# Normed activations turned by way of memory and 32x32 blocks, instead of by TensorE, in a transformer layer on one core

## The chip, the cores and the metric

The kernel runs on one core of a Trainium2 chip. The metric is the device time of one execution in microseconds (us). Engines: PE is TensorE, DVE is VectorE, ACT is ScalarE, POOL is GpSimd, SP is SyncE, which here issues every transfer.

## The reference, cut to what matters

```python
x = L0_attn_x                                   # (8, 512, 256) float32
h = layernorm(x)                                # rows of 256: (x - mean) / sqrt(var + 1e-5)
q, k, v = h @ Wq.T, h @ Wk.T, h @ Wv.T          # 16 heads of 16
w = sigmoid(q @ k.T / 4); w = w / (w.sum(-1) + 1e-6)
x = x + (w @ v) @ Wo.T
h = layernorm(x)
score = h @ w_router                            # the 384 of 512 rows with the highest score per batch
h[chosen rows] = gelu(h[chosen rows] @ w_block) # the others pass through
out = x + h
```

## The kernel before

There are eight batches of 512 rows of 256, and each batch is held as `[128, 4, 256]` (row `s*128 + p` on partition p). The projections contract over the 256 columns, so they need the normed x with its columns on the partitions: `xn_t[:, part, i, :]`, where i is the half of the columns and `part` is 0 for the float32r rounding of the value and 1 for the rest (`product` multiplies in three passes over such parts).

The program is a pipeline of steps. Step b, for b from -1 to 8, works on three batches at once: the attention of batch b, the projections of batch b+1, and all that comes behind the attention of batch b-1 (output projection, second norm, router, block, gelu). Steps 2 to 5 are one loop body. Each engine has its own instruction list, and semaphores are the only order between them. Every order below is written out by hand.

On PE a step has eight quads. A quad runs two score units, one weighted sum (`weighted_sum`, for the quad before), two more score units, and then the jobs that `QUAD_JOBS` gives to it. There `qk` are the four projections for q and k, `v` those for v, `y` the output projection, `nt` the turning of the normed x (eight transposes of 128x128 by `transposes`, four for each of i = 0, 1), `xt` the same for the second norm, `sc` the router scores as a row, `h` the block. The last number is the batch, relative to the step. So quad 2 does `y` 1 of batch b-1 and then `nt` 0 and 1 of batch b+1, and quad 3 ends with `qk` 0 of batch b+1, the first reader of the new `xn_t`.

On ACT a quad is four sigmoids of 128x1024 (`sigmoid`, L765), each of which must be done before the score unit two behind it may start, and behind them the copies that fit the quad (`behind`): `hi_part` (L740) takes `nt` from PSUM and writes the rounded part.

The order of DVE in a step b, where it matters here:

```text
stats_1(b+1)                                   (L882 to L899; POOL then raises to -1/2, L1374)
normalise(b-1, 3), split_rest(b, 2), (b, 3), set_values(b)
norm_1(b+1)                                    (L905, four instructions, writes xn)
stats_2(b-1, 0), normalise(b, 0), stats_2(b-1, 1)
lo_part nt 0, lo_part nt 1 of batch b+1        (L950: PSUM minus the rounded part)
norm_2(b-1), router(b-1), split_rest(b+1, 0), ...
... gelu(b-1, 0), take_values(b+1, 0), gelu(b-1, 1), take_values(b+1, 1)
```

`stats_2` first adds `y` to x1 (`residual`, L1038). `normalise` starts with a transpose of the weighted sums from PSUM (L998), which frees `ps_o` for PE.

POOL does `inverse_root` (L1374, a 128x4 power) for both norms, the rest part of the turned attention (L1379), and base and output sums (L1386, L1390, L1399).

SP's list in a step b: `spill` of `split` 2 and 3 of batch b to memory (`qk_parts`, L355, 512 KB each), `stack` back into `qk_st` for the head pairs 4 to 7 (L384, eight transfers onto 16 or 32 partitions, 1.5 MB), the load of x of batch b+2 (once xn of b+1 is written), then `spill` 0 and 1 and `stack` for batch b+1, the load of x1, and two output stores of batch b-1, which wait for POOL.

Of the kernel before, what the change touches and what calls it, by code (L numbers as in the profile page):

```python
# [26 lines left out]
P = 128  # L27
# [43 lines left out]
JOBS = [(quad, kind, i, m % MISC_BANKS, off) for m, (quad, kind, i, off) in enumerate(JOB_LIST)]  # L71
BANK = {(kind, i): bank for _, kind, i, bank, _ in JOBS}
assert len(JOBS) % MISC_BANKS == 0

# [19 lines left out]
def jobs_of(step):  # L94

    if not isinstance(step, int):
        return JOBS
    early = [job for job in JOBS if job[1] == "qk" and job[4] == 0]
    ahead = [job for job in JOBS if job[4] == 1]
# [39 lines left out]
def layer(nc, x, wq_t, wk_t, wv_t, wo_t, w_router, w_block, out):  # L139
    parts = nc.dram_tensor("qk_parts", (4 * PARTS + 2, P, S), F32, kind="Internal").ap()  # L140
    x_d = x.rearrange("b (s p) h -> b p s h", p=P)
    out_d = out.rearrange("b (s p) h -> b p s h", p=P)

    with ExitStack() as ctx:
# [13 lines left out]
        xn = sb("xn", [P, TC, H])  # L158
        xn_t = sb("xn_t", [P, 2, HC, S], F32R)
# [55 lines left out]
        turned = sem("turned")  # L215
        spilled = [sem(f"spilled{i}") for i in range(2)]
# [119 lines left out]
        def _(sp):  # L336
# [52 lines left out]

            def values(b, on):  # L390
# [15 lines left out]
                if on[2]:  # L406
                    value["normed"] = nth(b + 1, 1)
                if on[0] and not (isinstance(b, int) and b == 0):
# [326 lines left out]
        def _(act):  # L735
# [5 lines left out]

            def take_scores(b):
# [75 lines left out]
            def behind(b, on, r):  # L818
# [9 lines left out]
                if r == 2 and is_last(b):  # L828
                    half_hi_attention(0)
                for quad, kind, i, _, off in jobs_of(b):  # L830
# [48 lines left out]
        def _(dve):  # L879
# [40 lines left out]
            def norm_1(b, first):  # L920
                if not first:
                    dve.wait_ge(ready["nt"], nth(b - 1, 2, 1))
                row_norm(b, x_in, mean1, rstd1, rstd1_done, xn, ln1_done)
# [339 lines left out]
            def step(b, on):  # L1263
# [7 lines left out]
                early = isinstance(b, int) and b < 1  # L1271
                if on[1] and not early:
                    stats_1(b + 1)
# [8 lines left out]
                if on[1] and not early:  # L1282
                    norm_1(b + 1, False)
# [6 lines left out]
                if on[1] and not first:  # L1290
# [38 lines left out]
                if first:  # L1329
                    norm_1(1, False)  # L1330
# [16 lines left out]
            norm_1(0, True)  # L1347
# [11 lines left out]
        def _(pool):  # L1359
# [89 lines left out]
            def step(b, on):  # L1449
# [6 lines left out]
                if on[1]:  # L1456
                    inverse_root(b + 1, ve1, rstd1, stats1_done, rstd1_done)
# [9 lines left out]
                if on[-1]:  # L1467
                    output(b - 1, 1)

# [30 lines left out]
```

## Time and profile before

| | |
|---|---|
| median of 3 runs | 389.74 us (389.57 to 390.17) |
| profiled execution, its own time | 389.2 us |
| its span | 387.2 us |
| PE busy | 369.7 us, 95% |
| ACT busy | 314.6 us, 81% |
| DVE busy | 280.0 us, 72% |
| POOL busy | 91.2 us, 24% |
| transfers | 54.98 MB in 30,520 packets, 61% of the 16 DMA engines' time |
| granted PE clock | 9 tenths or more of full speed nearly throughout |

The profile is one execution on the chip. A "line" L476 is line 476 of the kernel. A step of the loop lasts 43.5 us: the transposes of quad 2 stand in the chain at 207.83, 251.31 and 294.78 us. Times in the views are from the start of the span.

### The profile page before, as it was taken

The page shows a single profiled execution, that of the slowest core. Times are in us where ns is not written, and L with a number is a line of the kernel's source. Part 1 is how long each engine was busy: PE and PEld are TensorE (multiplying, and loading weights), DVE is VectorE, ACT ScalarE, POOL GpSimd, SP SyncE. Part 2 cuts the span into 40 slices and gives each one's busy share as a digit, 9 for nine tenths or more (in the row PEclk, how much of TensorE's full clock was granted, in tenths as well). Part 3 has the DMA queues.
Part 4 walks back from the last instruction along what each step waited for, and adds up shares of the span by engine and source line. Part 5 has one row for each costly group of instructions (what it writes and reads, how often), then busy time and mean ns, then how long its engine had stood idle before and what let it go on. Part 6 is the DMA issues. An engine that isn't in the chain of part 4 may idle for free.

```text
span 387.2 us, 8028 instructions
## 1 busy us (share of the span) xinstructions
PE 369.7 (95%) x2766; PEld 214.5 (55%) x2766; DVE 280.0 (72%) x876; ACT 314.6 (81%) x389; POOL 91.2 (24%) x87
## 2 busy tenths in 40 slices
PE   5999999999999999999999999999999999998963
PEld 5864444546555465546555465545555466666563
DVE  4973435588768796588768796588767794587986
ACT  4377988889988998889988998889988996888812
POOL 4010011111721063111721063111721062110235
PEclk9999999999999999999999999999999999999988
DMA  6477577693949484784929486784939286800002
GB/s 203 163 183 145 137 163 164 139 186 101 184 155 172 136 163 130 196 183 113 212 109 176 134 150 135 199 180 114 207 115 158 106 163 226 160 7 2 3 27 81
DMA packets 30520, 54.98 MB, mean 142 GB/s; under 512 B 3168, under 2 KB 16352, under 8 KB 30496
## 3 DMA queue, kind: packets, MB, share of 16 engines
q1 hardware_dynamic: 30496, 54.67, 61.3%
q8 instruction: 14, 0.23, 0.3%
q14 instruction: 10, 0.08, 0.1%
HBM read 33.69 MB, written 20.97 MB: 141 GB/s over the span
## 4 chain that ended last, share of the span: by engine, by line
PE 86%; DVE 4%; ACT 4%; issue 2%; POOL 2%; DVEq 0%; POOLq 0%; ACTq 0%
PE ps_m L476 30%; PE ps_o L567 25%; PE ps_s L544 18%; ACT pr L765 4%; PE ps_m L461 3%; PE ps_o L616 3%; PE ps_s L594 2%; PE ps_s L476 1%; PE ps_m L521 1%; DVE stats L882 1%; PE ps_m L628 1%; PE ps_o L470 1%; DVE higher L1179 0%; POOL v_x L1364 0%; PE ps_m L639 0%
## 5 line engine op out<-in xcount | busy, mean ns | idle before, releaser
L765 ACT ACTIVATE pr<-ps_s 128x1024 f32<-128x1024 f32 x256 | 249.0, 1030 | 35.0 <-PE ps_s L544 30.3
L567 PE MATMUL ps_o<-pr,v_x 128*32 128x512 f32 x896 | 107.7, 598 | 0.3 <-DVE v_in L1024 0.2
L544 PE MATMUL ps_s<-qk_st 48*128 48x512 f32 x448 | 84.4, 451 | 0.9 <-ACT pr L765 0.8
L544 PEld LDWEIGHTS ps_s<-qk_st 48*128 48x128 f32 x448 | 36.3, 184 | 63.1 <-ACT pr L765 48.9
L567 PEld LDWEIGHTS ps_o<-pr,v_x 128*32 128x32 f32 x896 | 23.4, 109 | 50.6 <-issue 49.6
L1379 POOL TENSOR_TENSOR att_t<-att,att_t 128x512 fp32r<-128x512 f32 x14 | 18.1, 1292 | 130.5 <-ACT att_t L758 130.5
L1374 POOL TENSOR_TENSOR rstd<-ve,minus_half 128x4 f32<-128x4 f32 x15 | 15.8, 1050 | 126.7 <-DVE ve L899 126.7
L998 DVE STREAM_TRANSPOSE o_x<-ps_o 128x512 f32<-128x512 f32 x28 | 20.1, 717 | 20.1 <-PE ps_o L567 19.9
L956 DVE TENSOR_TENSOR split<-ps_m,split 128x512 fp32r<-128x512 f32 x32 | 22.0, 688 | 16.5 <-ACT split L751 16.4
L476 PE MATMUL ps_m<-wv,xn_t 128*128 128x256 f32 x192 | 26.9, 289 | 0.0
L476 PEld LDWEIGHTS ps_m<-wv,xn_t 128*128 128x128 f32 x192 | 23.6, 188 | 5.7 <-issue 5.7
L950 DVE TENSOR_TENSOR xn_t<-ps_m,xn_t 128x512 fp32r<-128x512 f32 x30 | 19.9, 686 | 9.2 <-ACT xn_t L740 9.2
L476 PE MATMUL ps_m<-xn_t,wq 128*128 128x512 f32 x96 | 26.4, 410 | 0.0
L476 PE MATMUL ps_m<-wb,xn_t 128*128 128x256 f32 x192 | 26.3, 293 | 0.0
L476 PE MATMUL ps_m<-xn_t,wk 128*128 128x512 f32 x96 | 25.8, 403 | 0.0
L476 PEld LDWEIGHTS ps_m<-wb,xn_t 128*128 128x128 f32 x192 | 24.5, 196 | 1.7 <-issue 1.6
L751 ACT CAST split<-ps_m 128x512 fp32r<-128x512 f32 x32 | 19.0, 595 | 7.1 <-PE ps_m L476 7.1
L476 PE MATMUL ps_m<-wo,att_t 128*128 128x256 f32 x168 | 23.8, 290 | 0.0
L476 PEld LDWEIGHTS ps_m<-wo,att_t 128*128 128x128 f32 x168 | 20.9, 188 | 4.5 <-issue 4.3
L1022 DVE COPY v_x<-ps_m 128x256 f32<-128x256 f32 x16 | 6.7, 420 | 22.9 <-PE ps_m L476 22.9
L1038 DVE TENSOR_TENSOR x<-ps_m,x 128x512 f32<-128x512 f32 x14 | 9.7, 692 | 16.3 <-PE ps_m L476 16.3
L476 PEld LDWEIGHTS ps_m<-xn_t,wq 128*128 128x128 f32 x96 | 16.8, 188 | 7.6 <-issue 3.4
(123 smaller groups left out, 497.7 us busy)
## 6 DMA issues: line engine op xcount, KB each, us to landing
qk_st<-qk_parts SPq DMA_DIRECT2D x62, 256.0 KB, 5.9
qk_parts<-split SPq DMA_DIRECT2D x28, 512.0 KB, 2.8
qk_st<-qk_parts SPq DMA_DIRECT2D x62, 128.0 KB, 6.6
out<-y_out SPq DMA_DIRECT2D x16, 256.0 KB, 3.6
x_in<-in_L_attn_x SPq DMA_DIRECT2D x7, 512.0 KB, 9.5
x<-in_L_attn_x SPq DMA_DIRECT2D x7, 512.0 KB, 4.7
qk_parts<-split SPq DMA_DIRECT2D x8, 256.0 KB, 3.2
x_in<-in_L_attn_x SPq DMA_DIRECT2D x2, 256.0 KB, 2.9
```

Source lines behind the costliest of these rows:

```text
L461: mm = nc.tensor.transpose(ps_m[bank][:, s * P:(s + 1) * P], src[:, s, c * P:(c + 1) * P], ident[:, :])
L476: mm = nc.tensor.matmul(ps_out, left(l, c), right(r, c), start=c == 0 and n == 0, stop=c == HC - 1 and n == len(PASSES) - 1)
L544: mm = nc.tensor.matmul(ps_s[:, n % 2, tile * S:(tile + 1) * S], k_st[rows, pair, kc * P:(kc + 1) * P], q_st[rows, pair, :], start=True, s ...
L567: mm = nc.tensor.matmul(ps_o[j * VW:(j + 1) * VW, :], v_x[:, kc, GROUP * g + j, :], pr[:, p, kk, j, :], start=kc == 0, stop=kc == TC - 1)
L616: mm = nc.tensor.matmul(ps_o[j * VW:(j + 1) * VW, 0:Q], v_x[:, kc, GROUP * g + j, :], weights[:, j % 2, j // 2, :], start=kc == 0, stop=kc ...
L751: nc.scalar.copy(split_part(i, 0), ps_m[bank_of("qk", i, b)][:, :]).then_inc(part1, 1)
L765: nc.scalar.activation(pr[:, r % 2, kk, 2 * pair:2 * pair + 2, :].rearrange("p j q -> p (j q)"), ps_s[:, n % 2, :], ACT.Sigmoid, scale=SCA ...
L950: nc.vector.tensor_tensor(dst[:, 1, i, :], ps_m[BANK[kind, i]][:, :], dst[:, 0, i, :].bitcast(F32), ALU.subtract).then_inc(taken[kind], 1)
L956: nc.vector.tensor_tensor(split_part(i, 1), ps_m[bank_of("qk", i, b)][:, :], split_part(i, 0).bitcast(F32), ALU.subtract).then_inc(taken[" ...
L998: nc.vector.transpose(o_x[:, :, :].rearrange("p c w -> p (c w)"), ps_o[:, :]).then_inc(o_turned, 1)
L1374: nc.gpsimd.tensor_tensor(rstd[:, :], ve[:, :], minus_half[:, :], ALU.pow).then_inc(rstd_done, 1)
L1379: nc.gpsimd.tensor_tensor(att_t[:, 1, i, :], att[:, i, :], att_t[:, 0, i, :].bitcast(F32), ALU.subtract).then_inc(att_lo, 1)
```

## The change

For batches 0 and 1 nothing changes in how they are turned. For batches 2 to 7, in steps 1 to 6, the jobs `nt` and their two copies and two subtractions are gone, and this takes their place:

1. DVE writes xn with its columns in another order (`block_norm`), one step ahead: `stats_1(b+2)` and `norm_1(b+2)` now stand at the end of step b, ahead of and behind `take_values(b+1, 1)`, and POOL's `inverse_root(b+2)` behind the last output sum of the step.
2. SP stores xn to memory at the head of its step (512 KB, 4 KB for a partition), waits for the store, and reads it back in four transfers of 128 KB, one onto each 32 partitions, in runs of 256 bytes (64 columns). Only then does it spill and stack.
3. DVE turns the blocks with two 32x32 transposes of 128x512 (`turn_blocks`), where norm_1 stood. They wait for the four transfers.
4. ACT copies the two halves from SBUF to `xn_t` part 0 (`hi_blocks`), at the place of the old copies but no longer behind a PE job.
5. DVE subtracts for part 1 (`lo_blocks`), at the place of the old subtractions. Both inputs are now in SBUF.

```diff
+TURNED = 2
+JOBS = [job for job in EARLY_JOBS if job[1] != "nt"]
...
+            def blocks_to_memory(value):
+                if value["turned"] is not None:
+                    sp.wait_ge(blocks_turned, value["turned"])
+                sp.wait_ge(ln1_done, value["normed"])
+                sp.dma_start(xn_d, xn[:, :, :]).then_inc(blocks_out, 16)
+            def blocks_from_memory(value):
+                sp.wait_ge(blocks_out, value["written"])
+                by_row = xn_d.rearrange("(q j) t h -> j t q h", j=BLOCK)
+                for g in range(P // BLOCK):
+                    width = HC * BLOCK
+                    sp.dma_start(xn_b[g * BLOCK:(g + 1) * BLOCK, :, :].rearrange("j (t q) w -> j t q w", t=TC),
+                                 by_row[:, :, :, g * width:(g + 1) * width]).then_inc(blocks_in, 16)
...
+                if "written" in value:
+                    blocks_to_memory(value)
                 if on[0] and not (isinstance(b, int) and b == 0):
+                    if "written" in value:
+                        blocks_from_memory(value)
                     spill(value, 2)
                     spill(value, 3)
                     stack(value, 1)
...
+            def hi_blocks(b, i):
+                act.wait_ge(blocks_turned, nth(b - TURNED, 2, 1))
+                act.wait_ge(ready["qk"], nth(b - 1, 4, 3))
+                nc.scalar.copy(xn_t[:, 0, i, :].rearrange("p (s j) -> p s j", j=BLOCK), xn_c[:, :, i, :]
+                               ).then_inc(hi["nt"], 1)
...
+            def block_norm(b):
+                dve.wait_ge(rstd1_done, nth(b, 1))
+                for s in range(TC):
+                    op = nc.vector.tensor_scalar(xn[:, s, :].rearrange("p (g c i) -> p c g i", c=HC, i=BLOCK),
+                                                 x_in[:, s, :].rearrange("p (c g i) -> p c g i", c=HC, i=BLOCK),
+                                                 mean1[:, s:s + 1], rstd1[:, s:s + 1], ALU.subtract, ALU.mult)
+                op.then_inc(ln1_done, 1)
+            def turn_blocks(b):
+                dve.wait_ge(blocks_in, nth(b - TURNED, 64, 63))
+                if not (isinstance(b, int) and b == TURNED):
+                    dve.wait_ge(hi["nt"], nth(b - 1, 2, 1))
+                for half in range(2):
+                    own = slice(half * BLOCKS // 2, (half + 1) * BLOCKS // 2)
+                    nc.vector.transpose(xn_c[:, own, :, :].rearrange("p s c j -> p (s c j)"),
+                                        xn_b[:, own, :].rearrange("p s w -> p (s w)")).then_inc(blocks_turned, 1)
+            def lo_blocks(b, i):
+                dve.wait_ge(hi["nt"], nth(b, 2, i))
+                nc.vector.tensor_tensor(xn_t[:, 1, i, :].rearrange("p (s j) -> p s j", j=BLOCK), xn_c[:, :, i, :],
+                                        xn_t[:, 0, i, :].bitcast(F32).rearrange("p (s j) -> p s j", j=BLOCK),
+                                        ALU.subtract).then_inc(taken["nt"], 1)
...
-                if on[1] and not early:
-                    stats_1(b + 1)
...
-                if on[1] and not early:
-                    norm_1(b + 1, False)
+                if turning:
+                    turn_blocks(b + 1)
...
+                if turning:
+                    lo_blocks(b + 1, 0)
+                    lo_blocks(b + 1, 1)
+                elif on[1] and not first:
                     lo_part("nt", b + 1, 0, xn_t)
                     lo_part("nt", b + 1, 1, xn_t)
...
                     gelu(b - 1, 1)
+                if on[2] and not first:
+                    stats_1(b + 2)
                 if on[1]:
                     take_values(b + 1, 1)
+                if on[2] and not first:
+                    norm_1(b + 2)
...
                 if on[-1]:
                     output(b - 1, 1)
+                if on[2] and not (isinstance(b, int) and b == -1):
+                    inverse_root(b + 2, ve1, rstd1, stats1_done, rstd1_done)
```

## Rows read from the trace of the kernel before

**Rows 1.** Page, part 4: the chain that ended last, by engine.

```profile
PE 86%; DVE 4%; ACT 4%; issue 2%; POOL 2%; DVEq 0%; POOLq 0%; ACTq 0%
```

**Rows 2.** Busy time of each engine over one full step (windows view).

```profile
207.80:251.30 43.50, 43.50 (x311) 23.72 (x310) 33.44 (x102) 38.38 (x48) 11.83 (x10) 1.00 0.72 156
```

**Rows 3.** The chain from 251 us on (start, length, what).

```profile
251.31 0.87 PE ps_m L461 x8
...
255.37 1.58 PE ps_m L476 x6
```

**Rows 4.** Timeline, end of a step; brackets: idle before it, releaser.

```profile
231.96 2.58 POOL L1399 TENSOR_TENSOR y_out<-base,h_out 128x512 f32<-128x512 f32 x2
...
235.54 0.42 DVE L1022 COPY v_x<-ps_m 128x256 f32<-128x256 f32 x1 [2.46 <-PE ps_m L476]
...
236.22 1.40 DVE L882 BATCH_NORM_STATS2 stats<-x_in 128x6 f32<-128x256 f32 x4
...
238.59 1.02 POOL L1374 TENSOR_TENSOR rstd<-ve,minus_half 128x4 f32<-128x4 f32 x1 [4.05 <-DVE ve L899]
...
243.33 1.37 DVE L905 TENSOR_SCALAR xn<-x_in,mean,rstd 128x256 f32<-128x256 f32 x4
```

**Rows 5.** Timeline of the next step, up to the first projection of its successor.

```profile
246.63 0.69 DVE L1038 TENSOR_TENSOR x<-ps_m,x 128x512 f32<-128x512 f32 x1 [1.92 <-PE ps_m L476]
...
249.09 0.72 DVE L998 STREAM_TRANSPOSE o_x<-ps_o 128x512 f32<-128x512 f32 x1 [0.99 <-PE ps_o L567]
...
251.35 0.69 DVE L1038 TENSOR_TENSOR x<-ps_m,x 128x512 f32<-128x512 f32 x1 [0.58 <-PE ps_m L476]
251.79 1.07 ACT L740 CAST xn_t<-ps_m 128x512 fp32r<-128x512 f32 x2 [0.34 <-PE ps_m L461]
...
252.75 1.96 ACT L765 ACTIVATE pr<-ps_s 128x1024 f32<-128x1024 f32 x2
...
253.67 1.29 DVE L950 TENSOR_TENSOR xn_t<-ps_m,xn_t 128x512 fp32r<-128x512 f32 x2
253.81 1.01 POOL L1374 TENSOR_TENSOR rstd<-ve,minus_half 128x4 f32<-128x4 f32 x1 [10.68 <-DVE ve L899]
```

**Rows 6.** Durations by line: count, then min/median/max in ns.

```profile
L1011 DVE STREAM_TRANSPOSE att<-att_x x14: 711/711/714, 46.8 to 329.5; 128x512 f32<-128x512 f32 x14
...
L1086 DVE SCALAR_TENSOR_TENSOR base<-xn,passed,x x4: 444/474/1043, 359.4 to 362.7; 128x256 f32<-128x256 f32 x4
```

**Rows 7.** Timeline: VectorE with two SBUF inputs beside GpSimd, twice.

```profile
6.50 0.69 DVE L963 TENSOR_TENSOR wq<-pr,wq 128x512 fp32r<-128x512 f32 x1
6.51 1.56 POOL L1374 TENSOR_TENSOR rstd<-ve,minus_half 128x4 f32<-128x4 f32 x1 [2.81 <-DVE ve L899]
...
359.40 1.43 DVE L1086 SCALAR_TENSOR_TENSOR base<-xn,passed,x 128x256 f32<-128x256 f32 x2
359.82 0.73 POOL L1406 TENSOR_TENSOR att_t<-att,att_t 128x256 fp32r<-128x256 f32 x1 [15.86 <-ACT att_t L790]
```

**Rows 8.** Page, part 6 (KB each, us to landing); windows (last: GB/s).

```profile
qk_parts<-split SPq DMA_DIRECT2D x28, 512.0 KB, 2.8
...
x_in<-in_L_attn_x SPq DMA_DIRECT2D x2, 256.0 KB, 2.9
...
236.00:238.00 2.00, 2.00 (x20) 0.44 (x18) 1.93 (x9) 1.93 (x2) 0.00 (x0) 1.00 1.08 364
245.90:254.90 9.00, 9.00 (x71) 4.78 (x72) 6.43 (x20) 7.51 (x9) 1.01 (x1) 1.00 0.91 159
```

**Rows 9.** SP issues the tiles of pairs 4 to 7, and how long they take.

```profile
245.89 3.60 SPq L384 DMA_DIRECT2D qk_st<-qk_parts  x8
...
qk_st<-qk_parts SPq DMA_DIRECT2D x3, 256.0 KB, 5.3
```

**Rows 10.** Timeline where the first full batch ends (step 0 to step 1).

```profile
64.97 0.72 DVE L998 STREAM_TRANSPOSE o_x<-ps_o 128x512 f32<-128x512 f32 x1
...
67.43 0.62 ACT L758 CAST att_t<-att 128x512 fp32r<-128x512 f32 x1 [0.41 <-DVE att L1011]
```

More of the change, by code:

```diff
@@ L70 @@
 JOB_LIST = [(quad, *job) for quad, jobs in enumerate(QUAD_JOBS) for job in jobs]
-JOBS = [(quad, kind, i, m % MISC_BANKS, off) for m, (quad, kind, i, off) in enumerate(JOB_LIST)]
-BANK = {(kind, i): bank for _, kind, i, bank, _ in JOBS}
-assert len(JOBS) % MISC_BANKS == 0
+EARLY_JOBS = [(quad, kind, i, m % MISC_BANKS, off) for m, (quad, kind, i, off) in enumerate(JOB_LIST)]
+BANK = {(kind, i): bank for _, kind, i, bank, _ in EARLY_JOBS}
+assert len(EARLY_JOBS) % MISC_BANKS == 0
+TURNED = 2
+JOBS = [job for job in EARLY_JOBS if job[1] != "nt"]
 LAST = B - 1
@@ L98, in jobs_of @@
     early = [job for job in JOBS if job[1] == "qk" and job[4] == 0]
-    ahead = [job for job in JOBS if job[4] == 1]
+    ahead = [job for job in EARLY_JOBS if job[4] == 1]
     if step == -1:
@@ L215, in layer @@
         turned = sem("turned")
+        blocks_out = sem("blocks_out")
+        blocks_in = sem("blocks_in")
+        blocks_turned = sem("blocks_turned")
         spilled = [sem(f"spilled{i}") for i in range(2)]
@@ L405, in values @@
                         value["scored", g] = None if first else (m - 1) * UNITS + (g + 1) * UNITS // GROUPS
-                if on[2]:
+                if on[1]:
                     value["normed"] = nth(b + 1, 1)
+                    if not (isinstance(b, int) and b + 1 < TURNED):
+                        first_turned = isinstance(b, int) and b + 1 == TURNED
+                        value["turned"] = None if first_turned else (b + 1 - TURNED) * 2
+                        value["written"] = nth(b + 1 - TURNED, 16, 15)
                 if on[0] and not (isinstance(b, int) and b == 0):
@@ L829, in behind @@
                     half_hi_attention(0)
+                if r == 2 and on[1] and not (isinstance(b, int) and b + 1 < TURNED):
+                    hi_blocks(b + 1, 0)
+                    hi_blocks(b + 1, 1)
                 for quad, kind, i, _, off in jobs_of(b):
@@ L918, in stats_1, with norm_1 @@
                 row_stats(b, stats1, mv1, mean1, ve1, stats1_done)
[L920 to L923, printed above, removed]
+            def norm_1(b):
+                if isinstance(b, int) and b <= TURNED:
+                    if b > 0:
+                        dve.wait_ge(ready["nt"], nth(b - 1, 2, 1))
+                else:
+                    dve.wait_ge(blocks_out, nth(b - 1 - TURNED, 16, 15))
+                if isinstance(b, int) and b < TURNED:
+                    row_norm(b, x_in, mean1, rstd1, rstd1_done, xn, ln1_done)
+                else:
+                    block_norm(b)
+            def block_norm(b):
[18 more added lines that the diff above has]
+                                        ALU.subtract).then_inc(taken["nt"], 1)
             def stats_2(b, i):
@@ L1270, in step @@
                 first = isinstance(b, int) and b == -1
-                early = isinstance(b, int) and b < 1
-                if on[1] and not early:
-                    stats_1(b + 1)
+                turning = on[1] and not (isinstance(b, int) and b + 1 < TURNED)
                 if on[-1]:
@@ L1289, in step @@
                     stats_2(b - 1, 1)
-                if on[1] and not first:
+                if turning:
+                    lo_blocks(b + 1, 0)
+                    lo_blocks(b + 1, 1)
+                elif on[1] and not first:
                     lo_part("nt", b + 1, 0, xn_t)
@@ L1329, in step @@
                 if first:
-                    norm_1(1, False)
+                    norm_1(1)
                 if on[-1]:
                     gelu(b - 1, 1)
+                if on[2] and not first:
+                    stats_1(b + 2)
                 if on[1]:
                     take_values(b + 1, 1)
+                if on[2] and not first:
+                    norm_1(b + 2)
                 if isinstance(b, int) and b == LAST - 1:
@@ L1346, in _ @@
             low_weights(0)
-            norm_1(0, True)
+            norm_1(0)
             low_weights(1)
@@ L1455, in step @@
                     return
-                if on[1]:
-                    inverse_root(b + 1, ve1, rstd1, stats1_done, rstd1_done)
+                if isinstance(b, int) and b == -1:
+                    inverse_root(0, ve1, rstd1, stats1_done, rstd1_done)
+                    inverse_root(1, ve1, rstd1, stats1_done, rstd1_done)
                 if on[-1]:
```

3 lines of the change are left out of this document (added).

## The prediction

> **What bounds the kernel now.** I read the page's chain first. PE is 86% of it [rows 1], so I ask what stands between PE's instructions. The windows view of one full step shows PE busy for all 43.50 us of it, ACT for 38.4 and DVE for 33.4, at a granted clock of 1.00, and transfers at 0.72 of the DMA engines [rows 2]. A loop step is a solid row of PE work, and time comes off only if PE does less and nobody else is late. The chain around the removed work shows its price: eight transposes hold PE for 0.87 us, and the next job that needs the result (`qk` 0) starts at 255.37 [rows 3]. Six steps lose them: at most 6 x 0.87 = 5.2 us. Then I went through the timeline of the step's end and of the quads behind it [rows 4, 5], asking who is late next.
>
> **The removal, and what limits it.** `y` 1 ends where the transposes start, at 251.31 [rows 3]. Without them PE reaches `qk` 0 at 255.37 - 0.87 = 254.50. It must then find `xn_t` complete. DVE gets to the two subtractions only after residual, statistics and the small instructions of `stats_2(b-1, 1)`, and that chain starts at `y` 1, at 251.35, not at the transposes. The subtractions start at 253.67 and take 1.29, so they are done at 254.96 [rows 5]. That order stays, and the 0.69 of a subtraction of 128x512 I take over for SBUF inputs, since L963 with two such inputs took 0.69 too [rows 7]. So `qk` 0 can start at 255.02, with 0.06 for the semaphore: a gain of 0.35 per step, not 0.87. ACT says nearly the same: it idled 0.34 before L740 [rows 5], so it was free at 251.45. Two copies from SBUF at 0.62 [rows 10], overlapping as the old pair did, take 1.1, and two sigmoids 1.96 [rows 5], so 254.51. The second of them frees the score unit ahead of `qk` 0. Two such units lay between the old sigmoids' end (252.75 + 1.96 = 254.71) and 255.37, 0.33 each, so 254.9. PE's 0.87 is cut to 0.35 by two others.
>
> **The subtractions beside POOL.** The old ones read PSUM and SBUF. The new ones read SBUF twice, and POOL's power starts at 253.81, 0.14 after the first [rows 5]. Rows 7 show both halves of what may happen. At 6.50 VectorE's L963 with two SBUF inputs started just ahead of POOL's power: VectorE took its usual 0.69 and POOL took 1.56 instead of 1.01, 0.55 more. At 359.40 two instructions with two SBUF inputs stood back to back, POOL's L1406 came at 359.82 between them, and the pair took 1.43. Of the four of this line the shortest took 0.44 and the longest, this second one, 1.04 [rows 6]. It ended at 360.83, 0.28 after POOL did. So here the first subtraction delays the power to 253.81 + 1.56 = 255.37, and the second waits for it. I let it start 0.15 before POOL's end, as the second of that pair did by its own 0.44, and it ends at 255.37 - 0.15 + 0.69 = 255.91, and `qk` 0 starts at 255.97: 0.60 later than before. That is the upper end. The lower is that POOL needs its input only at its start, for a 128x4 operand: then no wait, and -0.35. I take the upper, because the nearest rows show a wait until POOL's end each time. The power's own delay, 0.55, costs nothing: norm_2 reads it only after the subtractions. norm_2 and the router then end 0.95 later, and PE asks for them in quad 4, a whole quad on.
>
> The Trainium skill, "SBUF — State Buffer", section "Who interferes with whom", has a rule that speaks against this change: a DVE instruction with two SBUF inputs contends with a GpSimd instruction that reads SBUF, and whichever issues first holds the pair for its whole instruction. By that rule the sum is the one with +0.60; without it, the one with -0.35. The two pairs of rows 7 agree with it.
>
> **The way through memory.** First its start. In the old order DVE idles 2.46 us before L1022 at 235.54, waiting for `v` 1 [rows 4]. stats_1 (L882 at 236.22, power of POOL from 238.59, so 2.3 us) fits into it, done at 235.4. POOL's output sums end at 231.96 + 2.58 = 234.54, so the power runs 235.4 to 236.4, behind it norm_1 in 1.37 to 237.8 [rows 4]. The new write pattern I price at nothing: four instructions in 1.37 is the pace of L882's four over the same rows (1.40), so there is no faster mode to lose. So stats and norm are hidden under `v` 1. SP waits for 237.8. The store takes 2.8 us to land [rows 8], and the queue is still busy with the output at 236 to 238 [rows 8]: landed at 240.7. Reading back: x_in of 256 KB takes 2.9 [rows 8]. At 364 GB/s, the rate of 1 KB runs [rows 8], 0.7 of it is data, so 2.2 is fixed. The data part of 512 KB in 2,048 runs of 256 bytes has no row. Bounds: bytes at 159 GB/s, the rate of the stacks, which also land on few partitions [rows 8], give 3.3. Each run costing as much as one of 1 KB (45 ns on each of 16 engines, 128 runs each) gives 5.8. I take 4.0, nearer to the stacks, because the destination has their shape and the runs carry a quarter of a 1 KB run's bytes. So the blocks are in at 240.7 + 2.2 + 4.0 = 246.9.
>
> When are they needed? norm_1 stood at 243.33 and took 1.37 [rows 4]. turn_blocks takes two instructions of 0.71 [rows 6], 1.42, in its place. DVE then had waits of 1.92, 0.99 and 0.58 ahead of L1038, L998 and L1038 [rows 5]. The latest end that still meets the second residual at 251.35 is 246.63 + 0.99 + 0.58 = 248.2, so the blocks must be in by 246.78. At 246.9 DVE, and everything queued behind turn_blocks (both residuals, `normalise(b, 0)`, the subtractions), is 0.1 late. At 3.3 nothing is late, at 5.8 it is 1.9 late. This adds in full to `qk` 0, because the subtractions follow in order.
>
> The Trainium skill, "DMA: Bandwidth & Descriptors", sections "Specifications" and "Why small descriptors are slow", wants at least 512 B for full rate and counts 11 cycles for a 256-byte descriptor where its data needs 8. An estimate by that, 3.3 x 11/8 = 4.5 us, would make DVE 0.6 late instead of 0.1.
>
> SP is also blocked from 237.8 to about 242.5. Four issues at the 0.45 of L384's eight [rows 9] end it. Behind them queue the spills and the stack of pairs 4 to 7, issued at 245.89 before [rows 9]. The spills' 1 MB now follows the blocks: 246.9 + 2.9 at 364 GB/s puts the stack at about 249.8. The fourth of its eight tiles is issued 1.35 later and lands 5.3 after that [rows 9], at 256.4. The score unit that needs it comes behind `qk` 0, at 256.07 + 1.58 = 257.65. That fits with 1.2 to spare, and goes on fitting if the blocks are later, since both move together.
>
> **One gain at the start.** At the end of step 0 the old stats_1 held `normalise(0, 3)` back to 64.97, and ACT then idled 0.41 for the turned attention [rows 10]. With stats_1 moved into an idle stretch that gives 0.35 once.
>
> **Sum.** Six steps x (0.60 + 0.10) - 0.35 = +3.9 us. Against the profiled execution, 389.2 + 3.9 = 393.1. The median of the runs lies 0.5 above that execution, so 389.74 + 3.9 = 393.6.
>
> **The rivals.**
>
> *No wait for POOL, blocks in time (faster).* Six x -0.35 - 0.35 = -2.5, so 387.3. For it: the power reads only 4 elements a partition. Against it: POOL was itself held for 0.55 of the 0.69 that VectorE took, so the two do meet. It decides below a wait of 0.35. Chance 0.21. The full 5.2 + 0.35 = 5.6, 384.2, would need DVE's chain to start earlier, and nothing moves it: 0.03.
>
> *Blocks late.* At 5.8 us of data DVE is 1.9 late: with the wait for POOL 6 x 2.5 - 0.35 = +14.7, 404.4; without it 6 x 1.55 - 0.35 = +9.0, 398.7. For it: 2,048 small runs, a store and a load in series, a margin that is nil by my own sum. Against it: the data rate would have to fall to 90 GB/s. It counts from 0.3 late, +5 us. Chance 0.34.
>
> *The stack late instead.* If the first tiles landed 2.5 us later than I have it, PE would wait 1.3 in each step at quad 4: +8 on the forecast, 401. For it: the room is 1.2 us. Against it: 2.5 us is much beside the 5.3 that a tile takes to land. Chance 0.05.
>
> *The forecast*: 393.6, range 391.5 to 395.5, chance 0.37.
>
> **How the numbers follow.** A measurement tells 0.2%, 0.8 us, from no change. Faster: 0.24 from the first rival and its extreme, and a little of a partial wait, 0.26. Same: a wait for POOL of 0.25 to 0.45, or none with blocks slightly late, 0.10. Slower: the rest, 0.64. The range of all cases: its low end includes the first rival, 387.2; its high end cuts the worst of the late blocks, 402.5.
>
> **What would show it.** After the change: no L461 in steps 1 to 6. The power for the second norm at about 1.56 instead of 1.01, and the second lo_blocks at 1.1 to 1.2 instead of 0.69. PE idle about 1.5 us before `qk` 0 in each of the six steps, released by DVE. turn_blocks released by a transfer, at most some tenths late. A step of 44.2 us instead of 43.5. norm_1 hidden ahead of `normalise(b, 3)`. I am wrong if the subtractions don't stretch, if turn_blocks waits for microseconds, or if PE waits for the stack at quad 4.

## The result and the profile after

| | before | after |
|---|---|---|
| median | 389.57 us (389.32 to 390.17, 5 runs) | 387.36 us (387.26 to 389.27, 5 runs) |
| profiled execution, its span | 387.2 us | 387.5 us |

The ratio is 0.995, with a 95% interval of 0.9928 to 0.9972. The change makes the kernel 2.2 us faster. The prediction said 4 us slower. The time is the one that the first rival gave, 387.3.

The execution in which this first profile was taken was the longest of its kernel, 389.27 us, so its span can't be set against the one of before. A second profile of the same kernel (`after_again` below) took 387.37 us, span 385.6. The two differ in step 1 alone, and I read the steps behind it from the first.

Page, part 4 of the changed kernel: the chain that ended last, by engine.

```profile
PE 79%; DVE 6%; DMA 4%; ACT 4%; issue 3%; POOL 1%; SPq 1%; DVEq 0%; POOLq 0%; ACTq 0%
```

PE has lost 7 points against [rows 1], and DVE and the transfers now stand in the chain. The windows view of one full step has these columns: length, busy time of PE, PE's weight loads, DVE, ACT and POOL with their instructions, granted clock, share of the DMA engines, GB/s.

```profile
169.18:212.35 43.17, 42.90 (x300) 22.98 (x300) 34.80 (x104) 38.27 (x48) 12.24 (x11) 1.00 0.81 185
```

Against [rows 2] the step is 0.33 shorter, PE is busy for 0.60 less, and it now has 0.27 of idle time in it. So not all that PE no longer does comes off the step. The timeline of the changed kernel, end of a step and the next one up to `qk` 0, answers to [rows 4] and [rows 5]:

```profile
190.31 1.39 DVE L927 BATCH_NORM_STATS2 stats<-x_in 128x6 f32<-128x256 f32 x4
...
192.69 1.02 POOL L1456 TENSOR_TENSOR rstd<-ve,minus_half 128x4 f32<-128x4 f32 x1 [0.83 <-DVE ve L944]
...
193.74 1.38 DVE L980 TENSOR_SCALAR xn<-x_in,mean,rstd 128x256 f32<-128x256 f32 x4
...
195.21 0.36 SPq L405 DMA_DIRECT2D xn_blocks<-xn  x1
...
195.97 1.66 PE L510 MATMUL ps_m<-xn_t,wq 128*128 128x512 f32 x6
...
197.87 2.64 SPq L413 DMA_DIRECT2D xn_b<-xn_blocks  x4
...
203.42 1.30 DVE L992 STREAM_TRANSPOSE xn_c<-xn_b 128x512 f32<-128x512 f32 x2 [2.73 <-DMA xn_b<-xn_blocks]
...
205.64 3.60 SPq L394 DMA_DIRECT2D qk_st<-qk_parts  x8
...
206.41 0.72 DVE L1075 STREAM_TRANSPOSE o_x<-ps_o 128x512 f32<-128x512 f32 x1 [0.32 <-PE ps_o L601]
...
208.63 1.14 ACT L781 CAST xn_t<-xn_c 128x512 fp32r<-128x512 f32 x2
208.67 0.69 DVE L1115 TENSOR_TENSOR x<-ps_m,x 128x512 f32<-128x512 f32 x1 [0.58 <-PE ps_m L510]
...
211.01 1.29 DVE L998 TENSOR_TENSOR xn_t<-xn_c,xn_t 128x512 fp32r<-128x512 f32 x2
...
211.08 1.08 PE L578 MATMUL ps_s<-qk_st 48*128 48x512 f32 x4
211.13 1.44 POOL L1456 TENSOR_TENSOR rstd<-ve,minus_half 128x4 f32<-128x4 f32 x1 [10.92 <-DVE ve L944]
211.66 0.19 PEld L578 LDWEIGHTS ps_s<-qk_st 48*128 48x128 f32 x2 [0.40 <-ACT pr L807]
...
212.35 0.95 PE L510 MATMUL ps_m<-xn_t,wq 128*128 128x512 f32 x3 [0.19 <-DVE xn_t L998]
212.60 0.74 DVE L950 TENSOR_SCALAR xn<-x,mean,rstd 128x256 f32<-128x256 f32 x2 [0.30 <-POOL rstd L1456]
```

Four things are to be seen. Statistics, power and norm run under `v` 1, and the store is issued at 195.21, ahead of `qk` 2 at 195.97. The blocks are back and DVE starts to turn them at 203.42; it had waited for them, but still finds 0.32 and 0.58 of idle time later, ahead of L1075 and L1115, so the wait passes nothing on. At the end the two subtractions (L998) take 1.29, the pace of the old pair in [rows 5], while the power beside them takes 1.44. And two engines hold PE there: the second pair of the last four score matmuls waits 0.40 for a sigmoid of ACT (L807), so that the four take 1.08 instead of 0.73, and behind them PE waits another 0.19 for the second subtraction. The durations by line (minimum, median, maximum in ns) show the pace of all subtractions and powers:

```profile
L998 DVE TENSOR_TENSOR xn_t<-xn_c,xn_t x12: 681/684/693, 80.2 to 297.9; 128x512 fp32r<-128x512 f32 x12
```
```profile
L1456 POOL TENSOR_TENSOR rstd<-ve,minus_half x15: 1006/1017/1439, 6.5 to 342.1; 128x4 f32<-128x4 f32 x15
```

The chain of the changed kernel around this place shows what PE waits for last: the second residual, the statistics behind it, the two subtractions.

```profile
208.67 0.70 DVE x L1115
...
210.88 0.08 DVE ve L944
...
211.62 0.69 DVE xn_t L998
...
212.35 1.66 PE ps_m L510 x6
```

Page, part 6, of the changed kernel: KB each, us from issue to landing.

```profile
qk_parts<-split SPq DMA_DIRECT2D x28, 512.0 KB, 3.8
...
xn_blocks<-xn SPq DMA_DIRECT2D x6, 512.0 KB, 2.6
xn_b<-xn_blocks SPq DMA_DIRECT2D x24, 128.0 KB, 3.4
```

The spills take 3.8 instead of 2.8 [rows 8], since they now stand behind the blocks in the queue: without the blocks (e3 below) it is 2.8 again.

Step 1 is where the two profiles of this kernel part. PE in the first, then in the second:

```profile
81.63 1.63 PE L510 MATMUL ps_m<-xn_t,wq 128*128 128x512 f32 x6 [1.23 <-DVE xn_t L998]
84.45 0.73 PE L578 MATMUL ps_s<-qk_st 48*128 48x512 f32 x4 [1.19 <-DMA qk_st<-qk_parts]
```
```profile
80.75 1.64 PE L510 MATMUL ps_m<-xn_t,wq 128*128 128x512 f32 x6 [0.23 <-DVE xn_t L998]
```

To compare kernels I split the time at the first matmul of each `qk` 2 and `qk` 0 in the timeline. "Start" is from `qk` 2 of batch 1 (step 0) to `qk` 0 of batch 2 (step 1). "Tail 1" is from there to `qk` 2 in step 2. "Head" is `qk` 2 to `qk` 0 within a step (quads 0 to 3, where the transposes were), for steps 2 to 5.

| kernel, its profiled execution | start | tail 1 | head |
|---|---|---|---|
| before | 30.90 | 26.83 | 16.66 |
| after, first profile | 31.36 | 27.99 | 16.38 |
| after, second profile | 30.36 | 26.94 | 16.40 |
| e2, norm ahead alone | 30.58 | 26.83 | 16.67 |
| e3, no memory | 30.38 | 26.75 | 16.40 |
| e7, runs of 1 KB | 30.37 | 26.74 | 16.40 |
| e1, POOL reads long | 31.30 | 28.23 | 16.93 |
| e4, read back twice | 33.73 | 28.30 | 18.55 to 19.51 |
| e5, spread, two profiles | 30.77, 30.70 | 26.82, 26.75 | 15.79 |
| e6, spread, spill first | 31.61 | 26.76 | 15.79 |
| e8, spread, x1 load early | 29.77 | 26.85 | 15.79 |

A tail in steps 2 to 5 is 26.83 before and 26.78 after, so a full step gained 0.27 + 0.05 = 0.32.

### The profile page after: what moved, and what is told of

Its sections match the earlier page's. It is cut to its first block, busy times and chain, and to the rows that moved or that the text cites. A ratio compares the mean times of both kernels' runs of the same rounds, so it can differ in the third digit from the quotient of the medians.

```text
span 387.5 us, 7994 instructions
## 1 busy us (share of the span) xinstructions
PE 366.7 (95%) x2718; PEld 210.7 (54%) x2718; DVE 288.2 (74%) x888; ACT 314.4 (81%) x389; POOL 93.2 (24%) x87
## 4 chain that ended last, share of the span: by engine, by line
PE 79%; DVE 6%; DMA 4%; ACT 4%; issue 3%; POOL 1%; SPq 1%; DVEq 0%; POOLq 0%; ACTq 0%
PE ps_m L510 29%; PE ps_o L601 22%; PE ps_s L578 16%; ACT pr L807 3%; PE ps_o L650 3%; PE ps_s L628 2%; PE ps_o L504 2%; PE ps_m L495 2%; DMA qk_st<-qk_parts 2%; PE ps_s L510 1%; DMA qk_parts<-split 1%; DVE xn_t L998 1%; DMA xn_blocks<-xn 1%; DVE x L1115 1%; PE ps_m L555 1%
## 5 line engine op out<-in xcount | busy, mean ns | idle before, releaser
L807 ACT ACTIVATE pr<-ps_s 128x1024 f32<-128x1024 f32 x256 | 248.9, 1029 | 33.3 <-PE ps_s L578 28.4
L578 PE MATMUL ps_s<-qk_st 48*128 48x512 f32 x448 | 85.7, 452 | 2.4 <-DMA qk_st<-qk_parts 1.2
L1456 POOL TENSOR_TENSOR rstd<-ve,minus_half 128x4 f32<-128x4 f32 x15 | 17.7, 1178 | 108.3 <-DVE ve L944 108.3
L1075 DVE STREAM_TRANSPOSE o_x<-ps_o 128x512 f32<-128x512 f32 x28 | 20.0, 716 | 15.0 <-PE ps_o L601 15.0
L992 DVE STREAM_TRANSPOSE xn_c<-xn_b 128x512 f32<-128x512 f32 x12 | 7.8, 690 | 18.2 <-DMA xn_b<-xn_blocks 18.2
L510 PEld LDWEIGHTS ps_m<-xn_t,wk 128*128 128x128 f32 x96 | 17.3, 188 | 4.5 <-issue 1.0
L1481 POOL TENSOR_TENSOR y_out<-base,h_out 128x512 f32<-128x512 f32 x14 | 18.0, 1284 | 5.6 <-PE ps_m L662 3.9
```

The lines of the kernel that those rows point to most:

```text
L510: mm = nc.tensor.matmul(ps_out, left(l, c), right(r, c), start=c == 0 and n == 0, stop=c == HC - 1 and n == len(PASSES) - 1)
L578: mm = nc.tensor.matmul(ps_s[:, n % 2, tile * S:(tile + 1) * S], k_st[rows, pair, kc * P:(kc + 1) * P], q_st[rows, pair, :], start=True, s ...
L807: nc.scalar.activation(pr[:, r % 2, kk, 2 * pair:2 * pair + 2, :].rearrange("p j q -> p (j q)"), ps_s[:, n % 2, :], ACT.Sigmoid, scale=SCA ...
L992: nc.vector.transpose(xn_c[:, own, :, :].rearrange("p s c j -> p (s c j)"), xn_b[:, own, :].rearrange("p s w -> p (s w)")).then_inc(blocks ...
L1075: nc.vector.transpose(o_x[:, :, :].rearrange("p c w -> p (c w)"), ps_o[:, :]).then_inc(o_turned, 1)
L1456: nc.gpsimd.tensor_tensor(rstd[:, :], ve[:, :], minus_half[:, :], ALU.pow).then_inc(rstd_done, 1)
```

## The experiments

Theory A is what this profile suggests: POOL's power needs its operand only at its start, so nothing delays the second subtraction; PE's 0.87 is cut by DVE's chain behind the second residual; the way through memory is hidden. The rivals stand with each run. Each ratio is to runs of the kernel before on the same chip.

**e1, POOL reads for long.** Is it the length of POOL's reading that my forecast needed?

```diff
                     lo_attention(b - 1, 1)
+                    pool.wait_ge(stats2_done, nth(b - 1, 4, 3))
+                    nc.gpsimd.tensor_tensor(extra[:, :], x1[:, 0, :], x1[:, 1, :], ALU.add)
                     inverse_root(b - 1, ve2, rstd2, stats2_done, rstd2_done)
```

> The changed kernel, with a sum of 128x256 from two SBUF inputs on GpSimd (0.73 us in the trace of before) put just ahead of the power of the second norm, so that it starts beside the first subtraction. Nothing reads its result. Theory A: the two subtractions were not held because the power reads four elements and then only computes; a GpSimd instruction that reads all the time does hold one of them. Then one of the two subtractions takes 1.2 to 1.4 us instead of 0.69 in each of six steps, the first projection starts 0.5 to 0.7 us later, and the time is 3 to 4 us above the changed kernel, 390.5 to 391.5. Theory B (rival): VectorE keeps its reads whatever GpSimd does and only GpSimd waits; then all subtractions stay at 0.69 and the time stays at 387.4, or up to 0.5 more if the late power makes the second norm late.

Measured: 390.93 us (389.67 to 392.21, 10 runs), ratio 1.0028 (1.0013 to 1.0042), about 3.5 above the changed kernel; six heads that are 0.53 longer make 3.2 of it. The timeline of this kernel at the same place:

```profile
212.30 1.83 DVE L999 TENSOR_TENSOR xn_t<-xn_c,xn_t 128x512 fp32r<-128x512 f32 x2
...
212.42 1.16 POOL L1545 TENSOR_TENSOR extra<-x 128x256 f32<-128x256 f32 x1 [10.93 <-DVE ve L945]
...
213.55 1.46 POOL L1457 TENSOR_TENSOR rstd<-ve,minus_half 128x4 f32<-128x4 f32 x1
...
214.19 1.67 PE L511 MATMUL ps_m<-xn_t,wq 128*128 128x512 f32 x6 [0.72 <-DVE xn_t L999]
```
```profile
L999 DVE TENSOR_TENSOR xn_t<-xn_c,xn_t x12: 682/954/1222, 79.7 to 300.3; 128x512 fp32r<-128x512 f32 x12
```

Here is the wait that I had forecast: the pair takes 1.83 instead of 1.29, the longer subtraction 1.22, and the head is 0.53 longer. Here it comes with an instruction of 256 elements a partition and not with the power's 4. The power behind the sum was held again by the second subtraction (1.46). It held no subtraction; norm_2 waited 0.91 for it, off PE's path. Tail 1 of this profile, 28.23, has a granted clock of 0.94 with PE busy all the time, which adds to this execution, the slowest of its kernel, and is no part of the 0.53.

**e2, the norm a step ahead alone.** The kernel before, with these moves, POOL's power moved with them, and the transposes kept:

```diff
-                if on[1] and not early:
-                    stats_1(b + 1)
...
-                if on[1] and not early:
-                    norm_1(b + 1, False)
...
+                if on[2] and not first:
+                    stats_1(b + 2)
                 if on[1]:
                     take_values(b + 1, 1)
+                if on[2] and not first:
+                    norm_1(b + 2, False)
```

> The kernel before, with statistics, power and norm moved a step ahead and nothing else: the transposes stay on TensorE. Theory A: the gain of the change is from the removed transposes, cut to 0.3 to 0.35 us in a step by the subtractions behind the second residual; the move gives at most 0.35 us once, so 389.2 to 389.6. Theory B (rival): the move itself gives the gain, since it takes 2.3 us of statistics out of the head of each step; then 387.4.

Measured: 389.54 us (388.88 to 390.5, 12 runs), ratio 0.9998 (0.9987 to 1.001). Heads and tails are those of before. The start is 0.32 shorter, the size of the 0.35 of the prediction, but the total can't tell that from nothing.

**e3, no way through memory.** DVE turns xn itself; store and reads are left out.

```diff
-                dve.wait_ge(blocks_in, nth(b - TURNED, 64, 63))
+                dve.wait_ge(ln1_done, nth(b, 1))
...
-                                        xn_b[:, own, :].rearrange("p s w -> p (s w)")).then_inc(blocks_turned, 1)
+                                        xn[:, 2 * half:2 * half + 2, :].rearrange("p s w -> p (s w)")).then_inc(blocks_turned, 1)
```

> The changed kernel without the way through memory: VectorE's two transposes read xn at once, so the blocks don't reach their partitions and the result is not the reference's. Everything else is as in the changed kernel. Theory A: the transfers are hidden except in step 1 of some executions; the time is 387.0 to 387.4, the 2.7 to 4.6 us that VectorE waits for the blocks are gone, and step 1 has no wait of TensorE for q and k tiles. Theory B (rival): the transfers cost in every step, and the time falls by over 1 us, towards 385.5.

Measured: 386.95 us (386.83 to 387.3, 6 runs), ratio 0.9932 (0.9917 to 0.9948), with the heads of the changed kernel. So 6.3 MB of transfers, the issues and the late blocks cost at most a few tenths, which this can't tell from nothing.

**e4, the blocks read back twice.** How much room is there?

```diff
+                for g in range(P // BLOCK):
+                    width = HC * BLOCK
+                    sp.dma_start(xn_e[g * BLOCK:(g + 1) * BLOCK, :, :].rearrange("j (t q) w -> j t q w", t=TC),
+                                 by_row[:, :, :, g * width:(g + 1) * width]).then_inc(extra_in, 16)
```

> The changed kernel with the four reads of blocks issued twice, first into a buffer that nobody reads. The blocks are in 2.6 to 3.4 us later. Theory A: the margin is what VectorE still idles between the transposes and the second residual, 0.9 us (0.32 and 0.58 in the trace), and what is over it reaches the first projection in full: 1.7 to 2.5 us in each of six steps, 397 to 402 in all. Theory B (rival): the lateness is absorbed, as TensorE then catches up: under 390.

Measured: 410.26 us (407.86 to 412.08, 4 runs), ratio 1.053 (1.0489 to 1.0571), dearer than expected. Its timeline, and windows from `qk` 0 to `qk` 2 of three steps (columns as above):

```profile
208.17 1.66 PE L516 MATMUL ps_m<-xn_t,wq 128*128 128x512 f32 x6
...
218.89 1.30 DVE L998 STREAM_TRANSPOSE xn_c<-xn_b 128x512 f32<-128x512 f32 x2 [5.99 <-DMA xn_b<-xn_blocks]
...
222.23 1.92 PE L607 MATMUL ps_o<-pr,v_x 128*32 128x512 f32 x16 [0.72 <-DVE o_x L1081]
...
226.72 1.66 PE L516 MATMUL ps_m<-xn_t,wq 128*128 128x512 f32 x6 [1.91 <-DVE xn_t L1004]
```
```profile
131.62:161.71 30.09, 29.61 (x192) 15.27 (x192) 23.59 (x76) 22.54 (x29) 9.72 (x9) 0.89 0.78 165
181.22:208.17 26.95, 26.83 (x192) 14.51 (x192) 23.57 (x76) 23.55 (x31) 9.74 (x9) 1.00 0.85 182
272.29:300.56 28.27, 28.27 (x193) 15.03 (x193) 23.66 (x76) 22.44 (x29) 9.74 (x9) 0.94 0.84 175
```

From `qk` 2 to the turning it is 10.72 here and 7.45 (195.97 to 203.42) in the changed kernel, 3.27 more, and this head, 18.55, is 2.17 longer. So 1.1 us of lateness is free (0.9 of it are the idle times above, 0.32 and 0.58), and all beyond it reaches PE. PE then waits twice, for the turned sums (L607, 0.72) and for `qk` 0 (1.91). The second part of the bill I had not expected: in two of these tails the granted clock is 0.89 and 0.94, between the levels of 1.2 and 2.4 GHz, and the same 192 or 193 matmuls keep PE busy for 29.61 and 28.27 instead of 26.83. Tail 1 (83.99 to 112.29) has 0.94 too, and the head that ends at 181.22 has 0.91, with PE busy for 17.39 where the next head has 15.92. The tails at 131.62 and 272.29 stand behind heads in which PE had waited twice, 1.50 and 1.90 for the one, 0.79 and 1.91 for the other. But so does the tail at 226.72 (0.72 and 1.91), and its clock is 1.00. So it is not shown that these waits lowered it. Set against the second profile after, the heads of steps 2 to 6 cost 12.7 more (the one at the lower clock among them), the start 3.4, the tails of steps 1 to 5 6.5 (5.1 of them without tail 1).

**e5, the copies and subtractions spread.** If DVE's chain behind the second residual sets `qk` 0, half 0 can be done ahead of it. Two things move together: ACT's first copy goes between the two pairs of sigmoids of quad 2 instead of behind them, and DVE's first subtraction goes ahead of the second residual.

```diff
-                    hi_blocks(b + 1, 0)
...
                         if not is_last(b) and r == 6 and on[-1]:
                             gate(b - 1, 0)
+                        if r == 2 and on[1] and not (isinstance(b, int) and b + 1 < TURNED):
+                            hi_blocks(b + 1, 0)
...
                     normalise(b, 0)
+                if turning:
+                    lo_blocks(b + 1, 0)
                 if on[-1]:
                     stats_2(b - 1, 1)
                 if turning:
-                    lo_blocks(b + 1, 0)
                     lo_blocks(b + 1, 1)
```

> The changed kernel, with one of the two copies of ScalarE between the sigmoid pairs of quad 2 instead of behind them, and the first subtraction of VectorE ahead of the second residual instead of behind its statistics; the result is the reference's. Theory A: the six steps gained 0.28 us each instead of 0.87 because the subtractions (done at 212.30 in the trace of the changed kernel) and the sigmoids behind the copies stand in the way. Then the first projection starts at 211.85 instead of 212.35, a step's head is 0.5 us shorter, and the time is 2.5 to 3 us under the changed kernel, 384.4 to 384.9. Theory B (rival): ScalarE bounds the head in any order; then 0 to 0.1 in a step and 387.

Measured: 385.17 us (384.2 to 387.04, 6 runs), ratio 0.9884 (0.9863 to 0.9905). It beats both kernels. The head is 15.79: all of the 0.87 is off. The repeat, on the chip of e8:

> The kernel with the spread order once more, on the same chip as the one with the x1 load early: 385.2, and 30.8 from step 0 to step 1 if its profile is not disturbed.

It gave 384.77 us (384.38 to 386.29, 5 runs), ratio 0.9884 (0.9866 to 0.9902). Its timeline:

```profile
205.04 0.68 DVE L999 TENSOR_TENSOR xn_t<-xn_c,xn_t 128x512 fp32r<-128x512 f32 x1
...
205.71 0.69 DVE L1116 TENSOR_TENSOR x<-ps_m,x 128x512 f32<-128x512 f32 x1
...
208.01 0.69 DVE L999 TENSOR_TENSOR xn_t<-xn_c,xn_t 128x512 fp32r<-128x512 f32 x1
...
208.12 0.73 PE L578 MATMUL ps_s<-qk_st 48*128 48x512 f32 x4
208.16 1.41 POOL L1458 TENSOR_TENSOR rstd<-ve,minus_half 128x4 f32<-128x4 f32 x1 [10.93 <-DVE ve L945]
...
208.79 1.66 PE L510 MATMUL ps_m<-xn_t,wq 128*128 128x512 f32 x6
```

The first subtraction fits ahead of the residual and only one is left in the chain. The last four score matmuls take 0.73 again, since one copy less stands between ACT's sigmoids, and PE no longer waits. Neither move was run alone. In the trace of the changed kernel ACT's hold ends at 212.16 (211.08 + 1.08) and PE starts at 212.35, so by an estimate from these rows DVE's move alone would have given at most 0.19 of the 0.59 by which this head is shorter (16.38 to 15.79).

**e6, in step 1 the spill first.** The spread order still waited about 1 us in step 1, so I tried another order of SP there.

```diff
+                if isinstance(b, int) and b == 1:
+                    spill(value, 2)
                 if "written" in value:
                     blocks_to_memory(value)
```

> As e5, and in step 1 alone the first spill stands ahead of the store of blocks on the SyncE queue, where its data have been ready for 10 us. Theory A: the late tiles of step 1, for which TensorE waited 1.2 us in the trace of the changed kernel, are a matter of the transfers in front of them; with 1.4 us of data out of the way no execution waits, and the time is 0 to 0.5 under e5, with less spread. Theory B (rival): that wait was an accident of one execution and the order does nothing: as e5.

Measured: 386.33 us (384.75 to 387.68, 6 runs), ratio 0.9906 (0.9886 to 0.9926); the start is 31.61, 0.8 longer than in e5. My expectation failed. The store landed 4.3 after its issue, and DVE waited 4.8 for the blocks: the spill puts 512 KB more ahead of the store. In the next step a score unit also waited 0.69 for its tiles.

**e7, the blocks in runs of 1 KB.** The same bytes with 128 runs in a transfer instead of 512; they no longer lie in their places.

```diff
-                    sp.dma_start(xn_b[g * BLOCK:(g + 1) * BLOCK, :, :].rearrange("j (t q) w -> j t q w", t=TC),
-                                 by_row[:, :, :, g * width:(g + 1) * width]).then_inc(blocks_in, 16)
+                    sp.dma_start(xn_b[g * BLOCK:(g + 1) * BLOCK, :, :].rearrange("j (t q) w -> j t (q w)", t=TC),
+                                 xn_d[g * BLOCK:(g + 1) * BLOCK, :, :]).then_inc(blocks_in, 16)
```

> The changed kernel with the same bytes read back onto the same partitions, in runs of 1 KB instead of 256 bytes (each partition gets its own rows, so the blocks are not in their places and the result is not the reference's). It prices the small runs. Theory A: a run of 256 bytes costs more than a quarter of one of 1 KB; the four transfers are issued in 1.8 us instead of 2.64 and VectorE waits 0.8 to 1.6 us less for them, and since that wait is hidden the time stays within 0.5 of 387.4. Theory B (rival): the small runs cost nothing beside their bytes: the same wait to 0.3 us.

Measured: 387.09 us (386.8 to 387.23, 4 runs), ratio 0.993 (0.9915 to 0.9944), the time of the changed kernel. Its timeline has

```profile
195.76 1.74 SPq L411 DMA_DIRECT2D xn_b<-xn_blocks  x4
...
199.81 1.30 DVE L990 STREAM_TRANSPOSE xn_c<-xn_b 128x512 f32<-128x512 f32 x2 [1.21 <-DMA xn_b<-xn_blocks]
```

so 4.05 from the first read to the turning, against 5.55 (197.87 to 203.42). Runs of 256 bytes cost 1.5 us per step, and all of it is hidden.

**after_again, the changed kernel itself.**

> The changed kernel itself, for a profile of another execution. The first profiled one took 389.27 us where five others took 387.2 to 387.9. Theory A: its extra 2 us lie in step 1, where TensorE waited 1.2 us for the subtractions and 1.2 us for tiles; another execution has a first projection of step 1 at about 80.6 instead of 81.6, and a span of 385.4. Theory B: the extra lies in the clock or spread over all steps.

Measured: 387.14 us (386.78 to 388.8, 4 runs), ratio 0.9941 (0.992 to 0.9962). From `qk` 2 of batch 1 to `qk` 2 of step 2 it takes 57.30, where the first profile has 59.35: the extra 2 us of that one lie there. SP waited 4.19 for the store of step 1 there (63.98 to 68.17), here 2.80 (64.10 to 66.90).

**e8, the x1 load early.** e5, and in step 0 the load of x1 is taken from behind the stack:

```diff
                     load_x(b + 2)
+                early_x1 = isinstance(b, int) and b == 0
+                if early_x1:
+                    sp.dma_start(x1[:, :, :], x_d[b]).then_inc(turned, 16)
```

> The kernel with the spread order, and in step 0 alone the load of x1 is issued ahead of the spills of pairs 0 to 3 instead of behind the stack. Theory A (step 1 waits because its store of blocks queues behind stack and x1 load): the store lands in about 3 us instead of 4.3, VectorE's wait for the blocks in step 1 falls from 4.8 us to about 3, PE finds its operands for qk 0 of step 1, step 0 to step 1 is 30.0 instead of 30.8, and the whole is 384.4. Theory B (the stack alone fills the queue, or what is late there is something else): the store still takes about 4, and the time is that of the spread order, 385.2. If the load now delays the spills and the stack in step 0, score units of step 1 wait, and it is slower than 385.2.

Measured: 383.96 us (383.14 to 384.7, 4 runs), ratio 0.9862 (0.9847 to 0.9877), the fastest of all. Step 1 in the spread kernel's repeat, then in this one:

```profile
64.05 0.34 SPq L405 DMA_DIRECT2D xn_blocks<-xn  x1
67.30 2.73 SPq L413 DMA_DIRECT2D xn_b<-xn_blocks  x4
```
```profile
73.16 1.30 DVE L993 STREAM_TRANSPOSE xn_c<-xn_b 128x512 f32<-128x512 f32 x2 [3.88 <-DMA xn_b<-xn_blocks]
```
```profile
81.03 1.64 PE L510 MATMUL ps_m<-xn_t,wq 128*128 128x512 f32 x6 [0.91 <-DVE xn_t L999]
```
```profile
63.63 0.34 SPq L405 DMA_DIRECT2D xn_blocks<-xn  x1
66.27 2.72 SPq L413 DMA_DIRECT2D xn_b<-xn_blocks  x4
```
```profile
71.79 1.30 DVE L996 STREAM_TRANSPOSE xn_c<-xn_b 128x512 f32<-128x512 f32 x2 [2.93 <-DMA xn_b<-xn_blocks]
```
```profile
79.68 1.64 PE L513 MATMUL ps_m<-xn_t,wq 128*128 128x512 f32 x6
```

The store is waited for 3.25 in the one (64.05 to 67.30) and 2.64 in the other. The reads are 0.34 quicker too (5.86 and 5.52 from the first issue to the turning). Set against `qk` 2 of batch 1, at 50.33 and 49.91, DVE starts to turn 0.95 earlier, and the start is 0.93 shorter. The whole is 0.8 shorter by the medians, though the runs of the two overlap a little (384.38 to 386.29 and 383.14 to 384.7). (The 4.3 and 4.8 in the expectation are those of e6; in the repeat of e5 they are 3.2 and 3.9.) So PE's wait in step 1 of the spread kernel came from data that stood in the queue ahead of the store.

## Why the prediction was wrong

**The step that failed** is the second subtraction's wait for POOL: "So here the first subtraction delays the power to 253.81 + 1.56 = 255.37, and the second waits for it", taken as +0.60 a step, because "the nearest rows show a wait until POOL's end each time". The first half held. The power took 1.44 instead of 1.01, and norm_2 waits 0.30 for it, off PE's path. The second half did not: all twelve subtractions took 0.68 to 0.69. The sum's term should have been the lower end, -0.35; measured, a step gained 0.32. Six times 0.95 is 5.7, and with it the whole sign; the other 0.6 is the 0.10 a step for late blocks, which did not come either.

**Where it was misread.** The two cases of [rows 7] are different things. At 359.82 POOL ran a subtraction of 128x256 (0.73). At 6.51 it ran a power of 128x4. There the subtraction ends at 6.50 + 0.69 = 7.19 and the power at 6.51 + 1.56 = 8.07, 0.88 later. In the changed kernel the first subtraction ends at 211.01 + 0.69 = 211.70 and the power at 211.13 + 1.44 = 212.57, 0.87 later; in e5's repeat it is 208.70 and 209.57, 0.87 again. So the power waits for one VectorE instruction and then runs 0.87 us more, while the next VectorE instruction with two SBUF inputs (211.62 to 212.31 in the changed kernel's chain) runs at its usual pace. The row at 6.50 says nothing of a wait of VectorE, since no instruction of that kind stood behind. Only the row at 359.82 did, and e1 put a sum of that size there: 1.22 for the held subtraction, 3.5 us for the kernel. That the power has done its reading at its start is the reading that fits all of this. No run separates it from the other differences: the sum also writes 256 elements where the power writes 4.

The rule of the Trainium skill, "SBUF — State Buffer", section "SBUF: two separate sides", says that the one who comes second is blocked for the other's whole instruction. e1's sum and subtraction agree with it in the main (1.16 instead of 0.73 and 1.22 instead of 0.69; the sum ends 0.59 behind the first subtraction, the second subtraction 0.55 behind the sum); the changed kernel's power does not, with 0.69 for a subtraction that runs during the power's last 0.9. Here the measurement decides.

**PE's 0.87 cut to 0.35** held, and by the two engines that the prediction named. DVE's bound was forecast 16.38 behind `qk` 2 (255.02 - 238.64) and PE started at 16.38; ACT's was forecast at 16.3 and came at 16.19. The size is 0.28 in the head: in the timeline of before the first matmul of `qk` 0 starts at 255.30, where I used the chain's 255.37, and 255.30 - 255.02 = 0.28. The reason, the orders of DVE and ACT around the second residual, is shown by e5, where other orders give the full 0.87; how much of it each order holds alone was not run. The prediction gave that 0.03, since "nothing moves it" within this change; that is true of the change, and moving one copy and one subtraction moves it.

**The way through memory.** Set against `qk` 2 (238.64 before, 195.97 after), the store was forecast for -0.8 and issued at -0.76, landed at +2.1 and +1.9, and the blocks were to be in at +8.3 and were at +7.45. The read cost 5.5 instead of 2.2 + 4.0. That puts them 0.8 before the forecast, with 0.9 to spare by the idle times behind them and 1.1 by e4, where I had no margin. e3 and e7 show that next to nothing of the way is paid for. SP's issues I had too cheap, 4 x 0.45 against 2.64, which cost nothing. The rival of late blocks is not what happened, but e4 shows that its price was right in kind, and low: DVE's lateness beyond the room reaches `qk` 0 in full, and there a lower clock came on top.

On the size of runs the Trainium skill, "DMA: Bandwidth & Descriptors", section "Why small descriptors are slow", lets a 256-byte descriptor pay 11 cycles for 8 of data. The runs agree in direction: 3.4 to land and 0.64 to issue for a transfer of 512 such runs, 2.6 and 0.42 for 128 runs of 1 KB.

**The stack** fits in the loop's steps, issued at 205.64, 1.5 earlier against `qk` 2 than forecast. In step 1 of the first profile a score unit did wait 1.19 for it.

**The gain at the start**, 0.35, is in e2's start (0.32) and in e8's: 30.90 - 29.77 = 1.13 = 0.87 + 0.26.

**The account.** From `qk` 2 of batch 1 to the last projection (`qk` 2 of batch 7) it is 271.82 before and 269.88 in the second profile after, 1.94 less: 0.54 at the start, 1.27 in five heads, 0.13 in the tails. The medians are 2.2 apart, with 1.1 to 2.8 by the interval. In e8 the same stretch is 266.38, 5.44 less, and the medians are 5.5 apart; six times 0.87 and 0.26 is 5.5.

What stays open is why the store of step 1 lands late in some executions of the changed kernel and not in others, and why the clock was lower behind some waits of PE and not behind others of the same length: 0.94 in e1's tail 1 behind a wait of 1.19, 1.00 in the changed kernel's (81.63 to 109.62) behind one of 1.23.

## What to carry to other kernels

When two engines share a way into memory, ask how many elements the instruction moves, not only how long it lasts: here a power of 128x4 lasted longer than an instruction of 128x256 (1.01 and 0.73) and held no VectorE instruction beside it, while a sum of 128x256 did. A row that shows who waited for whom is evidence only for that direction. And when work is taken off the bounding engine, look for the instruction order of the engine that feeds its next job: here the places of one copy and one subtraction were worth about as much as the change itself (2.0 us by the medians of e5 and `after_again`, against 2.2).

## What the hardware showed

- A power of 128x4 on POOL takes 1.01 alone or beside a VectorE subtraction that reads PSUM and SBUF [rows 5], and 1.44 beside a VectorE subtraction of 128x512 with two SBUF inputs, and does not lengthen the next one (0.69). A sum of 128x256 there lengthens it to 1.22.
- The same 128 KB onto 32 partitions takes 0.64 us to issue and 3.4 to land in runs of 256 bytes, 0.42 and 2.6 in runs of 1 KB.
- With PE idle for up to 2 us before its jobs (e4), the granted clock of two later stretches was 0.89 and 0.94, and matmuls that kept PE busy for 26.83 in another step took 29.61 and 28.27. Behind the same waits another stretch kept 1.00.
